# A transformer block on one core: the first x in two loads, products of ones ahead of it, and w2 prepared earlier

### What does this kernel compute?

```python
# x: (8, 1024, 256) float32, 16 heads of 16, hidden size 1024
q = elu(x @ Wq.T + bq) + 1;  k = elu(x @ Wk.T + bk) + 1;  v = x @ Wv.T + bv
KV = einsum('bhsd,bhsm->bhmd', k, v)                       # per batch, over all 1024 tokens
Z = 1.0 / (einsum('bhsd,bhd->bhs', q, k.sum(axis=2)) + 1e-06)
attn = einsum('bhsd,bhmd,bhs->bshm', q, KV, Z)
x = layernorm(x + attn @ Wo.T + bo)
h = layer_norm(x, ln1_g, ln1_b) @ ternary(w1).T + b1       # ternary: clip(round(w / mean|w|), -1, 1) * mean|w|
h = layer_norm(gelu(h), ln2_g, ln2_b)
x = layernorm(x + h @ ternary(w2).T + b2)
```

### Which lines change?

The first x comes in two loads of one 128-row block each (its two blocks of channels), ahead of the others on the SyncE queue; wq is loaded from ScalarE's queue. ScalarE splits the first block before wq, VectorE follows block by block, and TensorE takes the first six products of the two query blocks as the parts arrive, the two query blocks side by side. Ten products of ones by ones go to TensorE before that; nothing reads their result. w2's rounding goes ahead of `make_kv(Half(1))`, its clipping behind it, the floor into step 0 of half 0. `w2_times_rows` goes ahead of the first turning of z, and `make_ce_rows` ahead of the low parts of z. The waits for the set-up move to the places that need it.

```diff
--- before.py
+++ after.py
@@ -249,6 +249,9 @@
         setup_made = sem("setup_made")
         prep = sem("prep")
         consts_made = sem("consts_made")
+        first_xt_loaded = sem("first_xt_loaded")
+        first_x_hi_made = sem("first_x_hi_made")
+        first_x_lo_made = sem("first_x_lo_made")
         w_hi_made = sem("w_hi_made")
         w_lo_made = sem("w_lo_made")
         t_filled, t_drained = sem("t_filled"), sem("t_drained")
@@ -303,8 +306,8 @@
             def load_xt(h):
                 sp.dma_start(xt_raw[:, h.par], xt_v[:, h.at(1)]).then_inc(xt_loaded[h.par], 16)
 
-            sp.dma_start(wq_raw, wq).then_inc(w_loaded[0], 16)
-            load_xt(Half(0))
+            sp.dma_start(xt_raw[:, 0, 0], xt_v[:, 0, 0]).then_inc(first_xt_loaded, 16)
+            sp.dma_start(xt_raw[:, 0, 1], xt_v[:, 0, 1]).then_inc(xt_loaded[0], 16)
             sp.dma_start(wkv_raw, wkv).then_inc(w_loaded[1], 16)
             load_xt(Half(1))
             sp.dma_start(w1_raw, w1.rearrange("p c h -> p (c h)")).then_inc(ffn_loaded[0], 16)
@@ -612,11 +615,31 @@
 
 
             tu, mu, fu = Uses(0, 0, 3), Uses(0, 0, 2), Uses(0, 0, 2)
+            pe.wait_ge(setup_made, 1)
+            for _ in range(RAMP):
+                pe.matmul(T[2][:, 0:P], ones[:], ones[:], start=True, stop=True)
+
+            def first_q(ec, w, xt, start=False, stop=False):
+
+                for c in range(EC):
+                    mm = pe.matmul(F[c][:], w[:, ec, c * P:c * P + P], xt[:, ec], start=start, stop=stop)
+                    if stop:
+                        mm.then_inc(f_filled, 1)
+
+            pe.wait_ge(first_x_hi_made, 1)
+            pe.wait_ge(w_hi_made, 1)
+            first_q(0, wq_hi, xt_hi, start=True)
+            pe.wait_ge(first_x_lo_made, 1)
+            first_q(0, wq_hi, xt_lo)
+            pe.wait_ge(w_lo_made, 1)
+            first_q(0, wq_lo, xt_hi)
+            pe.wait_ge(xt_made, 1)
+            first_q(1, wq_hi, xt_hi)
+            first_q(1, wq_hi, xt_lo)
+            first_q(1, wq_lo, xt_hi, stop=True)
+            for c in range(EC):
+                fu.take()
             pe.wait_ge(setup_made, SETUP)
-            pe.wait_ge(w_lo_made, 1)
-            pe.wait_ge(xt_made, 1)
-            for c in range(EC):
-                project_q(Half(0), c, fu)
             pe.wait_ge(prep, PREP_BK)
             pe.wait_ge(w_lo_made, 2)
             for t in range(NT):
@@ -644,7 +667,7 @@
             def w2_times_rows(tu):
 
                 u, bank = tu.take()
-                pe.wait_ge(t_drained, u)
+                pe.wait_ge(t_drained, u - 2)
                 pe.wait_ge(prep, PREP_TERN2)
                 for j in range(HC):
                     for part in (gc2_hi, gc2_lo):
@@ -656,6 +679,7 @@
 
                 u, bank = tu.take()
                 pe.wait_ge(t_drained, u)
+                pe.wait_ge(prep, PREP_PICK)
                 for i in range(2):
                     mm = pe.matmul(T[bank][:, i * E:i * E + E], pick[:, i], ce_rows[:], start=True, stop=True)
                 mm.then_inc(t_filled, 1)
@@ -695,14 +719,14 @@
                     for t in range(2, NT):
                         project_kv(t, mu)
                     kv_drained = mu.first + mu.k
+                if h.n == 0:
+                    w2_times_rows(tu)
                 pe.wait_ge(z_made, h.at(NT, NT))
                 for c in range(EC):
                     turn(tu, [(t, z[:, t, c * P:c * P + P]) for t in range(NT)])
                 h_turned = tu.first + tu.k
                 if late:
                     feed_2(h.ahead(-1), 0, mu)
-                else:
-                    w2_times_rows(tu)
                 if near:
                     sum_state(h.ahead(2), kv_drained)
                 pe.wait_ge(t_drained, h_turned)
@@ -844,15 +868,20 @@
                 act.wait_ge(xt_loaded[h.par], 16 * (h.n // 2 + 1) + 16 * h.lap)
                 act.activation(dst[:], xt_raw[:, h.par], ACT.Identity).then_inc(x_hi_made, 1)
 
+            act.dma_start(wq_raw, wq).then_inc(w_loaded[0], 16)
             act.dma_start(vec[:], vectors).then_inc(vec_loaded, 16)
             act.dma_start(bk_row, bk.rearrange("(a e) -> a e", a=1).to_broadcast([2, E])).then_inc(bk_loaded, 16)
-            act.wait_ge(setup_made, SETUP)
+            act.wait_ge(setup_made, 1)
             act.activation(table[:, 1:2], ones[:, 0:1], ACT.Exp)
+            act.wait_ge(first_xt_loaded, 16)
+            act.activation(xt_hi[:, 0], xt_raw[:, 0, 0], ACT.Identity).then_inc(first_x_hi_made, 1)
             weight_hi(0, wq_hi[:], wq_raw)
-            x_hi(Half(0), xt_hi)
+            act.wait_ge(xt_loaded[0], 16)
+            act.activation(xt_hi[:, 1], xt_raw[:, 0, 1], ACT.Identity).then_inc(x_hi_made, 1)
             weight_hi(1, wkv_hi[:], wkv_raw)
             x_hi(Half(1), at_hi)
             act.wait_ge(prep, PREP_VEC)
+            act.wait_ge(setup_made, SETUP)
             for c in range(EC):
                 exps_q(Half(0), c, fu)
             for t in range(NT):
@@ -878,7 +907,7 @@
                 if h.n >= 2:
                     mu.take()
                 hi_parts(a_hi_made, at_hi, tu)
-                for t in range(OT + NT * late):
+                for t in range(OT + NT * late + (h.n == 0)):
                     tu.take()
                 if near:
                     keys_values(h.ahead(2), 1, mu)
@@ -1116,11 +1145,11 @@
                 dve.wait_ge(x_hi_made, h.at(1, 1))
                 dve.tensor_tensor(lo[:], xt_raw[:, h.par], f32(hi[:]), ALU.subtract).then_inc(xt_made, 1)
 
-            dve.wait_ge(setup_made, SETUP)
-            dve.wait_ge(w_loaded[0], 16)
+            dve.wait_ge(first_x_hi_made, 1)
+            dve.tensor_tensor(xt_lo[:, 0], xt_raw[:, 0, 0], f32(xt_hi[:, 0]), ALU.subtract).then_inc(first_x_lo_made, 1)
             weight_lo(0, wq_raw, wq_hi[:], wq_lo[:])
-            dve.wait_ge(xt_loaded[0], 16)
-            x_lo(Half(0), xt_hi, xt_lo)
+            dve.wait_ge(x_hi_made, 1)
+            dve.tensor_tensor(xt_lo[:, 1], xt_raw[:, 0, 1], f32(xt_hi[:, 1]), ALU.subtract).then_inc(xt_made, 1)
             dve.wait_ge(vec_loaded, 16)
             done(dve.tensor_scalar(bq_plus_1[:], vec[:, 0:EC], 1.0, None, ALU.add))
             done(dve.tensor_scalar(minus_bq[:], vec[:, 0:EC], -1.0, None, ALU.mult))
@@ -1131,6 +1160,7 @@
             assert steps[0] == PREP_VEC
             settled()
 
+            dve.wait_ge(setup_made, SETUP)
             done(dve.tensor_copy(bk_parts[0:2, :], bk_row))
             done(dve.tensor_scalar(bk_last[:], bk_row, ident[0:2, 1:2], None, ALU.mult))
             done(dve.tensor_tensor(row_sign[:], ident[0:2, 0:1], ident[0:2, 1:2], ALU.subtract))
@@ -1214,21 +1244,20 @@
             done(dve.memset(unused[:, 2:3], 0.0))
             assert steps[0] == PREP_END and tu.k == T_PRO
             dve.wait_ge(rows_loaded, 48)
+            round_w(1, w2_raw)
+            done(dve.tensor_copy(gc2_hi[:], gc2[:]))
             make_kv(Half(1))
+            clip_w(w2_raw)
 
             def first_half_step(i):
                 if i == 0:
-                    round_w(1, w2_raw)
-                    done(dve.tensor_copy(gc2_hi[:], gc2[:]))
-                elif i == 1:
-                    clip_w(w2_raw)
-                elif i == 2:
                     floor_w(w2_raw, w2_t[:].rearrange("p j e -> p (j e)"))
                     done(dve.tensor_tensor(gc2_lo[:], gc2[:], f32(gc2_hi[:]), ALU.subtract))
-                else:
+                    assert steps[0] == PREP_TERN2
+                elif i == 3:
                     for r in range(2):
                         done(dve.tensor_scalar(pick[:, r], ones[0:2, :], ident[0:2, r:r + 1], None, ALU.mult))
-                    assert steps[0] == PREP_TERN2
+                    assert steps[0] == PREP_PICK
                     for par in (0, 1):
                         dve.memset(unused[:, par:par + 1], 0.0).then_inc(out_free[par], 16)
 
@@ -1280,9 +1309,9 @@
                     if near:
                         make_k(h.ahead(2), t, mu)
                 stats_drained = tu.first + tu.k
-                lo_parts(h_hi_made, h.at(EC), ht_hi, ht_lo, tu, scale="g1")
                 if h.n == 0:
                     make_ce_rows(tu)
+                lo_parts(h_hi_made, h.at(EC), ht_hi, ht_lo, tu, scale="g1")
                 if late:
                     gelu_moments(h.ahead(-1), stats_drained)
                 if h.n >= 2:
@@ -1389,11 +1418,13 @@
 PREP_ABS = 14
 PREP_TERN1 = 21
 PREP_END = 23
-PREP_TERN2 = 30
+PREP_TERN2 = 28
+PREP_PICK = 30
 
 ROUND = 1.5 * 2 ** 23
 
 FEED_2_AFTER = (1, 3)
+RAMP = 10
 LAPS = 5
 PEELED = (12, 13)
```

### What does the profiler show before the change?

The page is one execution under the profiler, slowest core; times in us unless marked ns, Lnnn a source line. Parts: engine busy times, 40 slices in busy tenths (PEclk is TensorE's granted clock), DMA queues, the critical chain, the costliest instruction groups (busy, mean ns, idle before and its releaser), DMA issues.

```text
span 635.6 us, 12091 instructions
## 1 busy us (share of the span) xinstructions
PE 596.8 (94%) x3878; PEld 525.2 (83%) x3878; DVE 529.3 (83%) x1335; ACT 384.0 (60%) x657; POOL 388.7 (61%) x557
## 2 busy tenths in 40 slices
PE   4996999999999999999999999999999999998795
PEld 3784688988888898888889888888889888886685
DVE  5766787879998789888898799887898798778786
ACT  6633847567584756757574775757477575604461
POOL 1405218369393857849395774939576592974873
PEclk9997999999999999999999999999999999999798
DMA  8401000010202020110202011020200101000002
GB/s 292 163 1 34 33 34 29 7 35 9 93 1 99 0 69 30 37 62 0 99 0 97 2 50 49 0 99 0 99 0 34 35 1 68 0 34 2 15 19 101
DMA packets 8385, 29.09 MB, mean 46 GB/s; under 512 B 1058, under 2 KB 1444, under 8 KB 8100
## 3 DMA queue, kind: packets, MB, share of 16 engines
q1 hardware_dynamic: 8208, 28.71, 12.9%
q10 hardware_dynamic: 148, 0.02, 0.0%
HBM read 20.33 MB, written 8.39 MB: 45 GB/s over the span
## 4 chain that ended last, share of the span: by engine, by line
PE 70%; DVE 18%; POOL 5%; issue 4%; ACT 2%; DMA 1%; DVEq 0%; ACTq 0%; SPq 0%; POOLq 0%
PE M L609 17%; PE F L591 15%; PE T L506 10%; PE F L518 7%; PE M L530 7%; PE state L543 4%; PE T L557 4%; PE T L569 4%; DVE y L1040 3%; DVE z L1061 3%; DVE st L1044 3%; DVE q_t L968 2%; DVE st L1021 1%; DVE g_lo L1095 1%; POOL mean_rows L405 1%
## 5 line engine op out<-in xcount | busy, mean ns | idle before, releaser
L1095 DVE SCALAR_TENSOR_TENSOR g_lo<-g,vec,g_hi 128x512 fp32r<-128x512 f32 x128 | 119.7, 937 | 31.4 <-ACT g_hi L835 30.9
L830 ACT ACTIVATE g<-F,b_all,step 128x512 f32<-128x512 f32 x128 | 99.6, 778 | 76.0 <-PE F L591 73.2
L609 PE MATMUL M<-w_t,g_hi 128*128 128x256 f32 x496 | 125.9, 291 | 1.9 <-DVE g_lo L1095 1.6
L609 PE MATMUL M<-w_t,g_lo 128*128 128x256 f32 x496 | 122.9, 283 | 0.0
L591 PE MATMUL F<-at_hi,w_t 128*128 128x512 f32 x256 | 107.1, 418 | 0.0
L434 POOL TENSOR_TENSOR r<-var,minus_half 128x4 f32<-128x4 f32 x16 | 17.5, 1091 | 143.8 <-DVE var L1053 143.8
L591 PE MATMUL F<-at_lo,w_t 128*128 128x512 f32 x256 | 101.2, 395 | 0.0
L609 PEld LDWEIGHTS M<-w_t,g_hi 128*128 128x128 f32 x496 | 94.4, 190 | 3.9 <-DVE g_lo L1095 2.0
L609 PEld LDWEIGHTS M<-w_t,g_lo 128*128 128x128 f32 x496 | 94.7, 191 | 1.2
L1021 DVE BATCH_NORM_STATS2 st<-T 128x6 f32<-128x512 f32 x128 | 87.4, 686 | 4.4 <-PE T L506 4.4
L835 ACT ACTIVATE g_hi<-g,vec 128x512 fp32r<-128x512 f32 x128 | 89.7, 713 | 0.0
(11 more groups left out here) (168 smaller groups left out, 1471.2 us busy)
## 6 DMA issues: line engine op xcount, KB each, us to landing
xt_raw<-in_x_turned SPq DMA_DIRECT2D x16, 512.0 KB, 3.7
x_bo<-in_x SPq DMA_DIRECT2D x16, 512.0 KB, 3.3
out<-y SPq DMA_DIRECT2D x15, 512.0 KB, 2.9
g<-in_w SPq DMA_DIRECT2D x2, 1024.0 KB, 8.8
attn<-in_wkv SPq DMA_DIRECT2D x1, 512.0 KB, 4.6
out<-y SPq DMA_DIRECT2D x2, 256.0 KB, 2.0
y<-in_wq SPq DMA_DIRECT2D x1, 256.0 KB, 2.8
y<-in_wo SPq DMA_DIRECT2D x1, 256.0 KB, 12.0
```

What stands on the lines that cost most here:

```text
L609: mm = pe.matmul(rows[:, 0:E], part[:, h.par, j, t * P:t * P + P], w2_t[:, j], start=(j == 0 and part is g_hi), stop=(j == HC - 1 and part ...
L830: act.activation(g[:, j], F[bank][:], ACT.Gelu, scale=step[:, 0:1], bias=b1_all[:, j:j + 1]).then_inc(gelu_made, 1)
L1095: dve.scalar_tensor_tensor(g_lo[:, h.par, j], g[:, j], vcol("g2", j), f32(g_hi[:, h.par, j]), ALU.mult, ALU.subtract).then_inc(g_lo_made, 1)
```

### What were the times without the change?

| | |
|---|---|
| median of three runs | 638.34 us (638.16 to 641.31) |
| the profiled execution | 637.35 us, span 635.6 us |
| TensorE products busy | 596.8 us, 94% of the span |
| VectorE busy | 529.3 us, 83% |
| ScalarE busy | 384.0 us, 60% |
| GpSimd busy | 388.7 us, 61% |
| share of TensorE in the chain that ended last | 70%, VectorE 18% |

### What was predicted before the run?

The change acts only on the first 60 us; behind that TensorE limits the whole run, so the lead should stay. 6.2 + 0.5 = 6.7 us off 638.34 gives 631.7 us, 8 times in 10 between 629.5 and 634.3.

### What happened to the run time?

The kernel now needs 1.1% less time.

The changed kernel takes 632.23 us (median of six runs, 630.44 to 634.18) against 639.01 us for the kernel before in six runs beside it. The ratio is 0.9892, 95% interval 0.9864 to 0.992: 1.1% faster, 6.8 us by the medians. The profiled executions say the same: 637.35 us before and 630.44 us after, spans 635.6 and 628.7 us.

What follows compares the result with a forecast made beforehand.

Steps and rivals of the forecast that it cites:

- The order on TensorE around z: Between z's first turning and feed_1: row products fill TensorE's idle time, state sum overlaps VectorE's low parts; 6.2 us less.
- the start: First queries: products begin near 5 us, end near 9.5; chain behind moves up about 1.5 us, 0.5 us kept.
- VectorE's steps: Rounding steps moved into VectorE's waits cost nothing; without 1.14 us of floor, low parts end near 57.0, not 57.75 us.
- the kept part: 0.5 us of the first queries' 1.5 us lead, left after the wait for the third half's x, landing at 21.0 us.
- the w2 term: Stretch from z's first turning to the first feed-forward product: state sum ends near 57.3 us, not 63.50; 6.2 us less.
- The way in which it could have been lost: Earlier phase makes each of sixteen halves meet its waits 0.6 us worse, 9.6 us in all, giving 641.5 us; slower 0.02.

Runs made afterwards that it cites:

- the w2 part alone: Kernel before plus early rounding and clipping of w2, row products ahead of z's turning, row copy ahead of z's low parts; 631.91 us, ratio 0.9883.
- the start part alone: Changed kernel with the w2 changes undone, leaving two loads, block-wise split and products of ones; 639.25 us, ratio 1.0 against the kernel before.

### Why was the prediction right?

**The order on TensorE around z: right, and the main cause.** The prediction said that the row products of w2 would fall into TensorE's idle time and the state sum would run beside VectorE's low parts, so that feed_1, the first feed-forward product, would start 6.2 us earlier; 0.5 us kept from the start came on top. It starts 7.03 us earlier, at 56.47 and not 63.50 us. Before, the row products waited for the low parts of z to be drained, ran 3.58 us at half the clock, and the state sum followed in 2.13 us; VectorE was busy for 0.41 of these 5.7 us. Now the row products run from 50.35 to 52.34 us, in what was TensorE's wait for z, and the state sum runs from 54.45 to 56.47 us, beside the low parts (54.56 to 55.95 us). From the end of z to feed_1 it takes 4.15 us and not 10.21, which is 6.06 of the 7.03 us. With the w2 part alone the kernel took 631.91 us, with the kernel before at 638.8 (ratio 0.9883, 0.9861 to 0.9904): all of the gain. With TensorE's order alone put back and VectorE's steps left early it took 637.25 us (ratio 0.9979): about 5.4 us of the 6.8 went away.

**VectorE's steps: right that moving them costs nothing, too small on what it frees.** The rounding and the clipping of w2 were to fit into VectorE's waits. The rounding now runs from 33.82 us, where VectorE had waited 1.35 us for the state sum. The timeline of the changed kernel shows the clipping in such a wait:

```profile
36.60 1.22 DVE L1190 TENSOR_SCALAR g<-g 128x2048 f32<-128x2048 f32 x1
38.38 0.17 DVE L1035 TENSOR_SCALAR den<-T 128x16 f32<-128x16 f32 x1 [0.55 <-PE T L560]
```

VectorE is idle for another 0.55 us behind it. The low parts of z were predicted to end at 57.0 us, 0.75 us earlier than before, and ended at 55.95. Of the missing 1.05 us, 0.24 are what the start had kept when GpSimd's power began, which the prediction counts by itself. Most of the rest is one thing that the prediction did not price. GpSimd's power of the first layer norm makes the reciprocal root that z needs, and the old clipping ran beside it. Taking the clipping away was counted at nothing there, but the pass made the power longer: 1.75 us with it, 1.03 without, 0.72 us on the way to z. A pass of the same shape put back at that place made the power 1.75 us again and moved z by 0.72 us against the power's start. The trace of before had it: GpSimd's power ended within 0.05 us of the VectorE pass beside it. The Trainium skill, page "SBUF — State Buffer", section "SBUF: two separate sides", says that a VectorE instruction that uses the port pair it shares with GpSimd holds it as an exclusive lock: whichever "starts first gets the pair for the whole instruction; the other fully blocks". The traces agree that the two hold each other up, but not with one lock for the whole power: the power had started 0.49 us ahead of the pass, and the pass ran its usual 1.22 us all the same. Nor did the power stand still for the whole pass, since then the 0.54 us left of its 1.03 would have come behind it, and only 0.04 to 0.05 did. How they share is open.

**The start: right that its lead is mostly lost, and not even the 0.5 us that was kept is there.** The prediction had TensorE begin near 5 us and end its first query products near 9.5, a lead of about 1.5 us in the chain behind them, most of it lost in the wait for the third half's x. Measured: the products run from 5.81 to 8.85 us, which is 3.19 us ahead of before, a lead of 1.51 us is left at 19 us, the load lands at 21.29 us, and 0.24 us of lead remains at the power. With the start part alone the kernel took 639.25 us (ratio 1.0, 0.9984 to 1.0016). So the kept part was set too high by 0.26 us or more. With the load moved ahead of two others its wait vanished, but only 0.43 us of extra lead reached the products with w1 at 31 us, and a fall of TensorE's clock then took more than that. No run shows that an earlier landing shortens the kernel.

**The sum.** 6.2 + 0.5 = 6.7 us predicted, 7.03 us at feed_1 and 6.8 us in the medians (631.7 predicted, 632.23 measured). Split in the same way, the w2 part gave 6.81 us (the stretch from VectorE's last keys ahead of w2's step 0 to feed_1 went from 18.68 to 11.87 us) and the start 0.22. So one term was 0.6 us too small and the other 0.3 us too large, and that they partly cancel is luck; the w2 term, nine tenths of the sum, was right within a tenth. The rest of the run kept the lead: 7.02 us at the attention of the second half, 6.9 us at the end of the span. The way in which it could have been lost, sixteen halves each meeting their waits 0.6 us worse, did not come about (its price was added up 0.2 us too high: 631.7 + 9.6 is 641.3 and not 641.5 us).

### What carries over to other kernels?

When an engine's queue holds a piece of work that nobody needs yet ahead of one that is needed, look for an earlier wait of that engine that is wide enough: here sixteen row products, 1.99 us at full clock, went into the 2.59 us in which TensorE waited for z, and the sum of the state into the next wait. What makes that possible is upstream, in another engine's order, and can move freely where that engine waits anyway. A lead at the very start is worth what it is behind the next load that does not move: compare the lead before and behind that wait. And "hidden behind another engine's work" holds only if the two don't slow each other: compare the length of that work with and without its neighbour. What holds feed_1 here now is the state sum behind the last keys, with VectorE's two steps for `pick` (1.30 us) ahead of those; no run moved them.

### What did the runs show of the hardware?

- GpSimd's power over 128x4 took 1.02 or 1.03 us in five traces and 1.75 us in the three that have a VectorE pass of 128x2048 (1.22 us) beside it, ending 0.04 to 0.05 us behind the pass.
- TensorE's clock falls to half at different places in the first 60 us from one execution to another: at 54 to 61 us in the kernel before, at 32 to 36 us with the earlier load (granted 0.61 and 0.53 in its two halves), at 16 to 20 us without the products of ones (0.55 and 0.59), and nowhere there in the profiled execution of the changed kernel, though its TensorE was busy for only 0.50 of the 2 us from 26 to 28. With TensorE's order put back it was busy for 0.53 of the same 2 us, and the clock was granted 0.66 and 0.50 in the 4 us behind. A state sum of sixteen products took 1.89 us at full clock and 3.49 us across such a fall, a loss of 1.60 us, more than the lead of the whole start at 19 us. The six timed runs of the changed kernel follow the mean granted clock: 630.44, 630.91 and 631.33 us at 0.992; 633.13, 633.84 and 634.18 us at 0.989, 0.987 and 0.986. What decides where it falls stays open.
- Behind ten products of ones, from 1.06 to 4.95 us, and an idle time of 0.86 us, the first real products went at about 0.47 us a pair; without them the first pairs took 0.99 and 0.85 us. The pitch tells it here: the granted clock is given as 1.00 for the first 12 us of both traces. The Trainium skill, page "TensorE: Matmul & The Clock Gate", section "What's actually happening", says that an idle array is clocked at 1.2 GHz and a busy one at 2.4 GHz; the two pitches agree with that, the product of 512 columns at 0.43 and at 0.23 us.
